# Loading the Gelu tables of the last layer behind the copy of the tokens, in a two-layer decoder on eight cores

## The chip, the cores and the metric

The kernel runs on one Trainium2 chip, on all 8 cores at once, with the same program on each core and no exchange between them. The time is the device time of the slowest core in microseconds (us). Three runs of the kernel before gave 150.19 us in the median (149.75 to 150.74).

Five engines of a core work beside each other, each through its own instruction list in order: TensorE (PE; its weight loads are shown apart, as PEld), VectorE (DVE), ScalarE (ACT), GpSimd (POOL) and SyncE (SP, which only issues transfers here). They wait for each other through semaphores.

## The reference, cut to what matters

The input is 32 sequences of 128 tokens with 128 features. Six blocks follow each other, each followed by a residual and a layer norm:

```python
x = _layernorm(x + _L0_attn_ref(x, ...))    # a selective state-space block
x = _layernorm(x + _L0_xattn_ref(x, ctx))   # cross attention, 1 head
x = _layernorm(x + _L0_ffn_ref(x, ...))     # 8 experts that choose tokens, gelu by tanh
x = _layernorm(x + _L1_attn_ref(x, ...))    # linear attention, 16 heads
x = _layernorm(x + _L1_xattn_ref(x, ctx))   # cross attention, 16 heads: softmax with exp
x = _layernorm(x + _L1_ffn_ref(x, ...))     # 6 experts, the best 2 for each token, exact gelu
```

The change touches the seam between the last two. The fifth block ends with `exp` of the scores, the product with the values, a division by the sums and a projection. The sixth is

```python
gate_logits = jnp.einsum('bsd,de->bse', x, Wg) + bg
topk_w, topk_idx = jax.lax.top_k(gate_logits, 2)
combine = ...                                   # softmax of the two, zero for the other four
h = jax.nn.gelu(jnp.einsum('bsd,edh->ebsh', x, W1) + b1, approximate=False)
y = jnp.einsum('ebsh,ehd->ebsd', h, W2) + b2
out = jnp.einsum('ebsd,bse->bsd', y, combine)
```

with 6 experts of 256 hidden features.

## The kernel before, in words

**Tiling.** Each core has 4 sequences. They form two lanes, 0 and 1, of two sequences (256 tokens) each. Both lanes go through the same steps, each with its own buffers and its own four banks of accumulators, and half a stage apart, so that an engine has work of the one lane while the other waits. Weights stay in on-chip memory and are all there long before the last block.

**Order.** Every engine has a list of steps (`run("act", [...])`, `run("pe", [...])` and so on) and a string of turns in `TURNS`, which says for each step in a row which lane goes next. The order of each engine's instructions is thus written out by hand. An engine that waits holds up all that stands behind the wait in its list. In TensorE's string letters stand for filler products on a constant tile.

**Tables of ScalarE.** ScalarE needs the table set of a function loaded ahead of it. `with_table(func)` (line 1334) issues a load (line 1338) when the set that was loaded last lacks the function, at the place in the instruction list where it is called; it waits for no semaphore. `Copy` and `Identity` go with any set, so most copies call nothing. `Exp` and `Tanh` share a set, and `Gelu` and `Tanh` share another.

**The seam.** ScalarE's list runs there as follows; the number after the stroke is the lane:

`x_p 4..7/1` (the last four `exp` of lane 1, line 1491), `e_xt/0` (copies the turned tokens of lane 0 from their bank to `T`, by `move`, line 1353), `x_sum/1` (copies the sums of lane 1's attention, line 1497), `e_gelu(0)/0` (the first gelu of lane 0, two activations, line 1518), `x_at/1` (a copy, line 1353), `e_gelu(1)/0`, `e_gelu(2)/0`, `e_tanh/0`, and so on.

TensorE's list at the same place is `x_values(2)/1` (line 803), `e_xt/0` (turns the tokens of lane 0, line 430), `x_values(3)/1` (line 803, waits for the last `exp` of lane 1), `e_gates/0` (gate scores, line 441, waits for the copy `e_xt/0`), `e_up(0)/0` first half (line 851), `x_rows/1` (line 814, waits for `x_sum/1`), `e_up(0)/0` second half, `e_up(1)/0`, `x_at/1` (line 430), `e_up(2)/0` (waits for the first gelu of lane 0 to have read its bank), and from there the products of both lanes' experts, lines 851 and 870, to the end.

`x_sum/1` waits for `x_values(3)/1`, and `e_gelu(0)/0` for both halves of `e_up(0)/0`. On VectorE the division of lane 1 (`x_div/1`, line 1249) waits for `x_rows/1` and stands ahead of lane 0's ranking of the gate scores.

The functions that the diff touches:

Of the kernel before, what the change touches and what calls it, by code (L numbers as in the profile page):

```python
# [19 lines left out]
ACT = mybir.ActivationFunctionType  # L20
# [154 lines left out]
def decoder(nc, x, ctx_t, mask, w, out):  # L175
# [5 lines left out]
    with stack:  # L181
# [1149 lines left out]
        def _(act):  # L1331
            now = [None]

            def with_table(func, name=None):

                if now[0] is None or func not in TABLES[now[0]]:
                    now[0] = name or next(n for n, functions in TABLES.items() if func in functions)
                    act.preload_act_table_set(now[0])  # L1338
# [9 lines left out]
            def move(dst, k, step, produced, bias=None, scale=1.0, rows=P, cols=W):  # L1348

                def moved(g):  # L1350
                    act.wait_ge(*at(g, produced))
                    kw = {} if bias is None else {"bias": bias}
                    act.activation(dst(g), bank[g][k][0:rows, 0:cols], ACT.Identity if bias is not None else ACT.Copy,  # L1353
                                   scale=scale, **kw).then_inc(sig(step, g), 1)
                return moved
# [143 lines left out]

            def e_xt(g):  # L1500

                with_table(ACT.Gelu)
                move(t_of, 1, "e_xt_sb", "e_xt")(g)

            def e_tanh(g):
# [5 lines left out]
            def e_gelu(e):  # L1511
# [21 lines left out]
                x_p(0), x_p(1), x_p(2), x_p(3), x_p(4), x_p(5), x_p(6), x_p(7),  # L1533
                x_sum, move(tile_of(3), 1, "x_at_sb", "x_at"),
                e_xt,
                e_gelu(0), e_gelu(1), e_gelu(2), e_tanh, e_gelu(3),
                e_gelu(4), e_gelu(5),
# [161 lines left out]
```

## Time and profile before

| | |
|---|---|
| median of 3 runs | 150.19 us (149.75 to 150.74) |
| the profiled execution | 149.59 us |
| its span, first to last instruction, slowest core (core 4) | 147.7 us; the eight cores lie between 146.6 and 147.7 us |
| granted TensorE clock, mean of each core | 0.993 to 0.998 of full speed |
| busy share on core 4 | PE 89%, PEld 63%, DVE 64%, ACT 48%, POOL 20% |
| table loads on ACT | 9 |

The times in the rows count from the span's start. A row of the timeline merges neighbouring instructions of one line (x2, x4); its second column is the time from the start of the first to the end of the last. What stands in brackets is how long the engine was idle before it and what ended that.

### The profile page before, as it was taken

The page shows a single profiled execution, that of the slowest core. Times are in us where ns is not written, and L with a number is a line of the kernel's source. Part 1 is how long each engine was busy: PE and PEld are TensorE (multiplying, and loading weights), DVE is VectorE, ACT ScalarE, POOL GpSimd, SP SyncE. Part 2 cuts the span into 40 slices and gives each one's busy share as a digit, 9 for nine tenths or more (in the row PEclk, how much of TensorE's full clock was granted, in tenths as well). Part 3 has the DMA queues.
Part 4 walks back from the last instruction along what each step waited for, and adds up shares of the span by engine and source line. Part 5 has one row for each costly group of instructions (what it writes and reads, how often), then busy time and mean ns, then how long its engine had stood idle before and what let it go on. Part 6 is the DMA issues. An engine that isn't in the chain of part 4 may idle for free.

```text
span 147.7 us, 3136 instructions; the slowest of 8 cores (146.6 to 147.7 us)
## 1 busy us (share of the span) xinstructions
PE 132.2 (89%) x1202; PEld 93.2 (63%) x1212; DVE 93.9 (64%) x323; ACT 70.4 (48%) x156; POOL 30.2 (20%) x50
## 2 busy tenths in 40 slices
PE   6979996999989989999999998998899699999950
PEld 2465445676354666876776595575556487998950
DVE  2549999858587468444375578985835077633692
ACT  3058978481111693245703444129739673473200
POOL 0420914974410400122001500100003001000011
PEclk9999999999999999999999999999999999999999
DMA  5899999956500000000000000000000000000002
GB/s 82 217 378 304 351 309 345 330 200 159 154 7 4 0 0 0 7 0 4 0 4 0 2 0 4 0 0 4 4 4 4 0 0 0 2 4 0 0 0 71
DMA packets 4758, 10.93 MB, mean 74 GB/s; under 512 B 514, under 2 KB 3528, under 8 KB 4360
## 3 DMA queue, kind: packets, MB, share of 16 engines
q1 hardware_dynamic: 4744, 10.74, 23.7%
q8 instruction: 9, 0.15, 0.4%
q14 instruction: 5, 0.04, 0.1%
HBM read 9.66 MB, written 1.05 MB: 72 GB/s over the span
## 4 chain that ended last, share of the span: by engine, by line
PE 59%; DVE 25%; ACT 7%; issue 5%; POOL 2%; POOLq 0%; DVEq 0%; ACTq 0%
PE bank L851 7%; DVE sm L912 6%; PE bank L870 6%; PE bank L659 6%; PE bank L411 4%; PE bank L738 3%; DVE A L977 3%; PE bank L430 3%; PE bank L630 3%; PE bank L448 3%; PE bank L435 2%; PE bank L423 2%; PE bank L642 2%; POOL sm L1554 2%; ACT L1338 2%
## 5 line engine op out<-in xcount | busy, mean ns | idle before, releaser
L1554 POOL TENSOR_TENSOR sm<-mv,neg_half 128x2 f32<-128x2 f32 x12 | 8.3, 695 | 76.2 <-DVE mv L920 76.1
L423 PE MATMUL bank<-warm 128*128 128x512 bf16 x65 | 17.7, 380 | 0.4 <-DVE sm L1197 0.2
L1518 ACT ACTIVATE HF<-bank,w_shapes 128x256 f32<-128x256 f32 x24 | 9.7, 479 | 10.3 <-PE bank L851 7.6
L912 DVE TENSOR_REDUCE sm<-bank 128x4 f32<-128x512 f32 (+2 forms) x20 | 11.0, 603 | 3.9 <-PE bank L761 2.1
L851 PE MATMUL bank<-T,w_mixture 128*128 128x256 f32 x48 | 12.7, 387 | 0.0
L870 PEld LDWEIGHTS bank<-w_mixture,HF 128*128 128x128 f32 x96 | 12.2, 192 | 0.4
L870 PE MATMUL bank<-w_mixture,HF 128*128 128x128 f32 x96 | 12.4, 276 | 0.0
L1338 ACT ACT_TABLE_LOAD x9 | 11.5, 1283 | 0.9 <-PEq L1692 0.7
L1353 ACT ACTIVATE A<-bank 128x256 f32<-128x256 f32 (+1 forms) x12 | 4.4, 382 | 15.0 <-PE bank L430 7.0
L423 PEld LDWEIGHTS bank<-warm 128*128 128x128 bf16 x75 | 7.2, 100 | 5.8 <-ACT sm L1429 0.4
L1353 ACT ACTIVATE T<-bank 128x256 f32<-128x256 f32 x10 | 3.8, 384 | 14.5 <-PE bank L430 14.5
L936 DVE TENSOR_SCALAR X<-R,mv,sm 128x128 f32<-128x128 f32 x24 | 7.5, 356 | 3.8 <-POOL sm L1554 3.7
L1310 DVE SCALAR_TENSOR_TENSOR R<-bank,sm,R 128x128 f32<-128x128 f32 x24 | 7.0, 344 | 3.4 <-PE bank L870 2.9
L659 PE MATMUL bank<-w_choice_down,HID 128*32 128x128 f32 x256 | 9.0, 276 | 0.0
L851 PEld LDWEIGHTS bank<-T,w_mixture 128*128 128x128 f32 x48 | 8.2, 190 | 0.8
L630 PE MATMUL bank<-w_choice,A 128*64 128x256 f32 x64 | 8.0, 387 | 0.3
L1160 DVE COPY HID<-bank 128x512 f32<-128x512 f32 x8 | 5.4, 684 | 3.4 <-PE bank L642 3.3
L659 PEld LDWEIGHTS bank<-w_choice_down,HID 128*32 128x32 f32 x256 | 6.4, 109 | 1.7 <-issue 1.2
L411 PE MATMUL bank<-warm 128*128 128x512 bf16 x13 | 5.7, 632 | 1.2 <-DVE warm L903 1.2
L1583 POOL TENSOR_SCALAR PT<-w_shapes,sm 128x128 f32<-128x128 f32 x8 | 4.2, 536 | 10.3 <-issue 10.3
L1481 ACT ACTIVATE QS<-bank 112x512 bf16<-112x512 f32 x8 | 4.1, 600 | 4.4 <-PE bank L738 4.4
L630 PEld LDWEIGHTS bank<-w_choice,A 128*64 128x64 f32 x64 | 4.3, 136 | 2.8 <-DVE HID L1160 0.7
(220 smaller groups left out, 271.0 us busy)
## 6 DMA issues: line engine op xcount, KB each, us to landing
w_choice<-in_w_choice SPq DMA_DIRECT2D x1, 2064.0 KB, 12.0
w_choice_down<-in_w_choice_down SPq DMA_DIRECT2D x1, 2048.0 KB, 17.9
w_mixture<-in_w_mixture SPq DMA_DIRECT2D x1, 1552.0 KB, 24.0
KS<-k_parts SPq DMA_DIRECT2D x4, 192.0 KB, 3.1
w_select<-in_w_select SPq DMA_DIRECT2D x1, 672.0 KB, 19.8
k_parts<-KPART SPq DMA_DIRECT2D x4, 128.0 KB, 2.6
w_cross<-in_w_cross SPq DMA_DIRECT2D x1, 384.0 KB, 6.4
A<-in_x SPq DMA_DIRECT2D x2, 128.0 KB, 3.6
```

The lines of the kernel that those rows point to most:

```text
L411: mm(bank[1][0][:], dense[:, 0:P], dense, start=True, stop=True)
L423: mm(bank[g][k][:], dense[:, 0:P], dense, start=True, stop=True)
L630: last = mm(bank[g][1 - p % 2][rows, hidden], tokens, w1[:, e, hidden], start=True, stop=True, skip_group_check=True)
L659: last = mm(bank[g][3 - half][32 * q:32 * q + 32, b * P:(b + 1) * P], HID[g][:, 2 * half + q // 2, spot:spot + CAP], w2[:, 4 * half + q, f ...
L851: last = mm(bank[g][e % 2][:, f * W:(f + 1) * W], we1[:, e, f * P:(f + 1) * P], flat(T[g]), start=True, stop=True)
L870: last = mm(bank[g][3 - e % 2][:, b * P:(b + 1) * P], HFW[g][:, e % 4, f * W + b * P:f * W + (b + 1) * P], we2[:, e, f, :], start=(f == 0) ...
L912: return dve.tensor_reduce(out_, in_, AX.X, op, negate=negate)
L936: dve.tensor_scalar(X[g][:, b, :], R[g][:, b, :], mv[g][:, b, 0:1], sm[6][g][:, b:b + 1], ALU.subtract, ALU.mult).then_inc(sig(f"n{n}_row{ ...
L1338: act.preload_act_table_set(now[0])
L1353: act.activation(dst(g), bank[g][k][0:rows, 0:cols], ACT.Identity if bias is not None else ACT.Copy, scale=scale, **kw).then_inc(sig(step, ...
L1518: act.activation(HFW[g][:, e % 4, f * W:(f + 1) * W], bank[g][e % 2][:, f * W:(f + 1) * W], ACT.Gelu, bias=piece["b1"][:, FT1 * e + f:FT1 ...
L1554: pool.tensor_tensor(sm[6][g][:, 0:GB], mv[g][:, :, 1], neg_half[:], ALU.pow)\
```

## The change: what it does

`e_xt` of ScalarE no longer asks for the set of `Gelu` ahead of its copy. The first call that asks for it is then the one in `e_gelu(0)` of lane 0, which stands behind `x_sum/1`.

```diff
             def e_xt(g):
 
-                with_table(ACT.Gelu)
                 move(t_of, 1, "e_xt_sb", "e_xt")(g)
```

`e_gelu` is as before: `with_table(ACT.Gelu)`, then its waits, then two activations. The number of loads stays at 9, and so does the order of all other instructions on every engine.

## Rows read from the trace of the kernel before

**Rows 1.** The page, part 1: busy time, share and instructions of each engine.

```profile
PE 132.2 (89%) x1202; PEld 93.2 (63%) x1212; DVE 93.9 (64%) x323; ACT 70.4 (48%) x156; POOL 30.2 (20%) x50
```

**Rows 2.** Chain of waits, 114 to 141 us: start, duration, what held the chain.

```profile
114.30 0.59 ACT HT L1491
...
114.91 1.28 ACT L1338
...
116.20 0.39 ACT T L1353
116.59 0.14 issue
116.73 0.58 PE bank L441 x4
...
119.80 0.98 PE bank L851 x4
...
137.08 3.58 PE bank L870 x32
```

**Rows 3.** Busy time of the engines in two stretches, with the granted clock.

```profile
114.90:117.30 2.40, 1.22 (x21) 0.98 (x22) 0.00 (x0) 2.15 (x3) 0.00 (x0) 1.00 0.00 0
117.30:140.70 23.40, 23.40 (x159) 21.16 (x159) 13.28 (x54) 10.50 (x28) 0.70 (x1) 1.00 0.00 1
```

**Rows 4.** Timeline around the seam: start, duration, engine, line, operation.

```profile
114.29 0.44 PE L430 MATMUL bank<-w_first,X 128*128 128x128 f32 x2
114.91 1.28 ACT L1338 ACT_TABLE_LOAD   x1
...
114.94 0.65 PE L803 MATMUL bank<-HT,VS 128*32 128x128 f32 x16 [0.21 <-ACT HT L1491]
116.20 0.38 ACT L1353 ACTIVATE T<-bank 128x256 f32<-128x256 f32 x1
116.48 0.59 ACT L1497 ACTIVATE A<-bank 128x512 f32<-128x512 f32 x1
116.70 0.52 PEld L441 LDWEIGHTS bank<-w_mixture,T 128*128 128x128 f32 x4 [1.38 <-issue]
116.73 0.58 PE L441 MATMUL bank<-w_mixture,T 128*128 128x6 f32 x4 [1.14 <-ACT T L1353]
...
117.47 0.58 PEld L814 LDWEIGHTS bank<-w_first,A 128*128 128x128 f32 x4
...
118.75 0.84 ACT L1518 ACTIVATE HF<-bank,w_shapes 128x256 f32<-128x256 f32 x2 [1.68 <-PE bank L851]
...
119.64 0.73 PEld L851 LDWEIGHTS bank<-T,w_mixture 128*128 128x128 f32 x4
...
119.83 0.38 ACT L1353 ACTIVATE A<-bank 128x256 f32<-128x256 f32 x1 [0.24 <-PE bank L430]
```

**Rows 5.** Timeline, the same steps of lane 0, 8 us earlier.

```profile
106.56 0.64 PE L803 MATMUL bank<-HT,VS 128*32 128x128 f32 x16
...
107.27 0.60 ACT L1497 ACTIVATE A<-bank 128x512 f32<-128x512 f32 x1 [0.99 <-PE bank L803]
107.92 0.31 PEld L814 LDWEIGHTS bank<-w_first,A 128*128 128x128 f32 x3 [0.46 <-ACT A L1497]
```

**Rows 6.** Timeline of ScalarE: two other table loads with their neighbours.

```profile
0.74 1.28 ACT L1338 ACT_TABLE_LOAD   x1 [0.74 <-PEq L1692]
7.43 0.28 ACT L1343 ACTIVATE w_gram<-bank 128x128 f32<-128x128 f32 x1 [5.41 <-PE bank L413]
...
12.08 0.47 ACT L1365 ACTIVATE T<-bank,w_first 128x256 f32<-128x256 f32 x1 [0.56 <-PE bank L430]
12.57 1.28 ACT L1338 ACT_TABLE_LOAD   x1
```

**Rows 7.** Timeline of ScalarE on core 0: the first gelu of lane 0.

```profile
117.70 0.84 ACT L1518 ACTIVATE HF<-bank,w_shapes 128x256 f32<-128x256 f32 x2 [1.68 <-PE bank L851]
```

## The prediction, made before the changed kernel ran

> **What bounds the kernel now.** I read the busy shares first: TensorE is the fullest engine, at 89% of the span, and ScalarE stands at 48% [rows 1]. A load on ScalarE can therefore only count where TensorE stands still for it. The chain of waits shows whether it does. Around 115 us the chain leaves TensorE and runs over ScalarE: the last `exp` of lane 1 ends at 114.89, the table load takes 1.28 us, the copy of lane 0's tokens 0.39, then the gate products begin at 116.73 [rows 2]. From there on the chain is TensorE without a break until 140.66 (137.08 + 3.58) [rows 2], and the windows say the same: 23.40 us busy out of 23.40 between 117.30 and 140.70, against 1.22 out of 2.40 in the stretch before, with the granted clock at 1.00 of full speed (2.4 GHz) in both [rows 3]. So the load lies on the path to the end, in a hole of a stage that TensorE otherwise fills. Whatever TensorE saves in this hole moves all that follows, unless the load, at its new place, makes a new hole.
>
> The timeline sizes the hole. `x_values(3)/1` runs from 114.94 to 115.59, and the gate products, which wait for the copy, follow 1.14 us later [rows 4]. That 1.14, not the load's 1.28, is the most the change can give: the last `exp` must release `x_values(3)/1` in any case, the order on TensorE stays, and nothing ahead of 114.89 moves.
>
> **The change part by part.**
>
> *Taken away: the load ahead of the copy.* The turned tokens are in their bank at 114.73 (114.29 + 0.44) [rows 4], so the copy has nothing left to wait for when the last `exp` ends. It starts at 114.91 at the latest, where the load started, and ends at 115.29 (0.38 long) [rows 4]. In the kernel before, the first weights of the gates began to load 0.12 us behind the copy's end (116.58 to 116.70) [rows 4]; now that is 115.41, while `x_values(3)/1` still runs. TensorE's own work then comes last: the gates start at about 115.59 instead of 116.73. Saved: **1.14 us**.
>
> *Moved with it: `x_sum/1`.* It stood behind load and copy and began at 116.48 [rows 4]. Now it waits for `x_values(3)/1`. In lane 0 the same copy began 0.07 us behind the same product (106.56 + 0.64 = 107.20, to 107.27) [rows 5], so I put it at 115.66 to 116.26, 0.82 us earlier than before. Its reader, `x_rows/1`, loaded its first weights at 117.47 [rows 4]; moved by 1.14 that is wanted at 116.33. In lane 0 this load began 0.05 us behind `x_sum` (107.87 to 107.92) [rows 5], here 116.31. It just fits; by the slower 0.12 of the gates it would be 116.38, late by 0.05. I take 0.04 off for this: the gain is **1.10 us**.
>
> *Added: the load between `x_sum/1` and the first gelu.* The load carries no wait, and the wait of the gelu stands behind it. ScalarE was idle for 1.68 us at this place [rows 4], which is the cover. A load begins 0.02 us behind the activation ahead of it (12.08 + 0.47 = 12.55, to 12.57) [rows 6], so here at 116.28, and is done at 117.56. The gelu began at 118.75 [rows 4]; moved by 1.10 it is wanted at 117.65. So the load is covered with **0.09 us to spare**. Behind it on ScalarE stand the gelus, `x_at/1` and `e_tanh/0`, and TensorE's `e_up(2)/0` waits for the first gelu. If the cover were gone altogether, the load's full 1.28 us would stand ahead of that gelu. A small miss costs little: TensorE was busy with `x_at/1` until 119.80 [rows 2], while the gelu ended at 119.59, so a gelu late by 0.1 or so is still met by other work, and at worst the lateness passes through one to one.
>
> *What does not change.* No transfer and no step of SyncE or GpSimd is issued or passed; ScalarE's instructions are the same in number. VectorE's `x_div/1` and all behind it follow `x_rows/1` and shift with it.
>
> **Weighing a rule against the rows.** From the start of the load to the start of the next activation took 1.29 us (114.91 to 116.20), and between the `exp` and the load lie 0.02 us [rows 2, 4]: the switch costs the load and nothing beside it. The Trainium skill, "ScalarE: Activation LUTs", section "What ACT_TABLE_LOAD costs", adds to each load a drain of about 1.38 us, 2.66 us in all. By that figure, as an estimate, the load in its new place would run out of its cover and the first gelu would begin at 118.94, later than before. The rows speak against it, so the sum keeps 1.28; the rival is below.
>
> **The sum.** The profiled execution took 149.59 us around a span of 147.7; the median of the runs is 150.19, 0.60 higher. All eight cores run the same list, and core 0 shows the same 1.68 us ahead of its first gelu [rows 7], so the slowest core gains what core 4 gains: 149.59 - 1.10 = 148.49 for that execution, and 150.19 - 1.10 = **149.1 us** for the median, 0.7% less. The bounds of the unknown steps are 1.14 (all fits) and about 1.0 (`x_rows/1` late by 0.05 and the gelu by another 0.1).
>
> **Rivals.**
>
> *Part of the hole stays* (chance 0.07). If the gates' weights cannot load beside `x_values(3)/1`, one weight load and its release stand in the open: 0.52 / 4 + 0.12 = 0.25 us [rows 4], and with the 0.04 the gain is 0.85: 149.3. For it speaks that no row shows the gates directly behind `x_values`; against it, that weight loads run ahead of products wherever TensorE is full (21.16 us of weight loads beside 23.40 of products) [rows 3].
>
> *The load waits for the gelu's release* (0.03; slower than before). If ScalarE held the load until what stands behind it can go, the load would begin at 117.65 and the gelu at 118.95 (1.28 and twice 0.01), 0.20 later than before. Then `e_up(2)/0`, whose weights loaded 0.05 behind the end of the gelu (118.75 + 0.84 = 119.59, to 119.64) [rows 4], comes 0.2 late and pushes the full stage: 150.4. It decides once the load begins later than about 117.45 (119.59 - 0.84 - 1.30); I expect 116.28. Against it: the first load of the program ran at 0.74 although the activation behind it did not start before 7.43 [rows 6].
>
> *A switch costs twice the load here* (0.03). If the activations around the new place must empty first, as they need not at the old place, by a time as long as the load again, the gelu starts at 116.28 + 2.56 = 118.84, 0.1 later than before: 150.3. The rows above count against it.
>
> *The load ends up where it was* (0.01): 150.2, no change. Which load is issued where follows from the order of the calls in the list, so I give it little.
>
> **How the numbers follow.** The forecast has 0.83; 0.03 remain for what I don't see. The time is that of the forecast, 149.1. The runs of before lie 0.44 below and 0.55 above their median, so the forecast alone spans 148.6 to 149.7. The range goes a little below this, to 148.4, and up to 150.0, which takes in the rival with part of the hole; the three that end at 150.2 to 150.4 are left out. About 1% is what a measurement of this kernel can tell from no change: 148.69 and 151.69. The largest gain that the hole allows, 1.14 us, is 0.76%, so faster by over 1% needs a disturbance of the measurement: 0.09. Slower by over 1% has no mechanism among the cases: 0.03. Within 1%: 0.88.
>
> **What would show it right or wrong.** In the profile after, the gates should start within 0.1 us of the end of `x_values(3)/1`, with the idle time of 1.14 gone; the load should stand between `x_sum/1` and the first gelu, starting at about 116.3; the idle time of ScalarE ahead of that gelu should shrink to at most 0.1; the chain should pass from `exp` to `x_values(3)/1` and gates without touching the load; and TensorE should be as full from there on as before, the end coming 1.1 us sooner. The prediction is wrong if the first gelu starts later than 117.8, if the load starts later than `x_sum/1` ends, or if a new idle stretch appears on TensorE ahead of `e_up(2)/0`.

## The result, and the profile after

The changed kernel takes **148.39 us** in the median (148.34 to 149.03, 4 runs) against 150.23 for the kernel before (149.75 to 150.74): a ratio of 0.9879 with a 95% interval of 0.9835 to 0.9923. That is 1.84 us less, where 1.10 was forecast, and 148.39 lies 0.01 us under the lower edge of the forecast's range, 148.4. More than the interval of one comparison can say comes out of the traces and the experiments below. (Executions in which some cores run nearly all the way at a granted clock of 0.81 to 0.87 take some 13 us longer and are left out of every median, count and ratio here, and the ratios also leave out those that took over 1.5% more than the fastest of their kernel.)

The profiled execution took 149.03 us, its slowest core (core 2) 147.1. The timeline of this core around the seam, to be laid beside [rows 4] (lines behind the edit are lower by one):

```profile
115.36 0.39 ACT L1353 ACTIVATE T<-bank 128x256 f32<-128x256 f32 x1
...
115.52 0.64 PE L803 MATMUL bank<-HT,VS 128*32 128x128 f32 x16 [0.21 <-ACT HT L1491]
...
116.10 0.61 PE L441 MATMUL bank<-w_mixture,T 128*128 128x6 f32 x4
116.24 0.60 ACT L1497 ACTIVATE A<-bank 128x512 f32<-128x512 f32 x1 [0.49 <-PE bank L803]
...
116.85 1.28 ACT L1338 ACT_TABLE_LOAD   x1
116.88 0.56 PEld L814 LDWEIGHTS bank<-w_first,A 128*128 128x128 f32 x4
...
118.15 0.84 ACT L1517 ACTIVATE HF<-bank,w_shapes 128x256 f32<-128x256 f32 x2
...
119.04 0.73 PEld L851 LDWEIGHTS bank<-T,w_mixture 128*128 128x128 f32 x4
```

What to see: the row of the gates (L441) has no idle time in brackets any more. The load stands between the sums (L1497) and the first gelu (L1517), and the gelu has no idle time either: the load ends at 118.13 and the gelu starts at 118.15. The 1.68 us that ScalarE waited there [rows 4] are gone: part went with the hole, the rest holds the load.

The chain of waits of the same core no longer touches the load:

```profile
114.88 0.60 ACT HT L1491
115.48 0.04 issue
115.52 0.64 PE bank L803 x16
116.17 0.54 PE bank L441 x4
...
119.20 0.98 PE bank L851 x4
...
136.48 3.58 PE bank L870 x32
```

From the end of the last `exp` to the end of the last row shown, where the chain leaves TensorE, it is now 140.06 - 115.48 = 24.58 us; in [rows 2] it was 140.66 - 114.89 = 25.77. So **1.19 us** went out of this path. The windows (duration, then busy time and instructions of PE, PEld, DVE, ACT and POOL, then the granted clock) say where: the stage behind the seam is as full as in [rows 3], and the stretch before it has lost its hole.

```profile
115.48:117.24 1.76, 1.72 (x24) 1.42 (x25) 0.00 (x0) 1.25 (x3) 0.00 (x0) 1.00 0.00 0
117.24:140.06 22.82, 22.82 (x157) 20.69 (x155) 13.26 (x53) 11.38 (x29) 0.70 (x1) 1.00 0.00 1
```

The stretch from lane 1's last `exp` to the span's end can be read for each core, and it is the best measure of what the change did, because the 114 us ahead of it differ by up to 1.7 us between cores and executions (113.81 to 115.48 in this execution alone):

| kernel, profiled execution | last `exp` to the end, each of the 8 cores | first gelu behind the last `exp` |
|---|---|---|
| before | 32.74 to 32.82 us | 3.87 us |
| after | 31.57 to 31.65 us | 2.68 us |

All eight cores gained 1.14 to 1.19 us here. The other 0.7 us of the 1.84 must come from elsewhere.

### The profile page after: what moved, and what is told of

It is laid out like the page before. It is cut to its first block, busy times and chain, and to the rows that moved or that the text cites. A ratio compares the mean times of both kernels' runs of the same rounds, so it can differ in the third digit from the quotient of the medians.

```text
span 147.1 us, 3136 instructions; the slowest of 8 cores (145.5 to 147.1 us)
## 1 busy us (share of the span) xinstructions
PE 132.2 (90%) x1202; PEld 92.9 (63%) x1212; DVE 93.8 (64%) x323; ACT 70.5 (48%) x156; POOL 30.2 (21%) x50
## 4 chain that ended last, share of the span: by engine, by line
PE 55%; DVE 25%; ACT 5%; DMA 5%; issue 4%; POOL 2%; SPq 1%; POOLq 1%; DVEq 0%
PE bank L851 7%; DVE sm L912 6%; PE bank L870 6%; PE bank L659 6%; DMA A<-in_x 5%; PE bank L738 3%; DVE A L977 3%; PE bank L430 3%; PE bank L423 3%; PE bank L630 3%; PE bank L448 3%; PE bank L642 2%; DVE st L917 2%; POOL sm L1553 2%; PE bank L435 2%
## 5 line engine op out<-in xcount | busy, mean ns | idle before, releaser
L1517 ACT ACTIVATE HF<-bank,w_shapes 128x256 f32<-128x256 f32 x24 | 9.7, 478 | 8.6 <-PE bank L851 5.9
```

Of the source, the lines that this page charges most:

```text
L1517: act.activation(HFW[g][:, e % 4, f * W:(f + 1) * W], bank[g][e % 2][:, f * W:(f + 1) * W], ACT.Gelu, bias=piece["b1"][:, FT1 * e + f:FT1 ...
```

## The experiments

**E1 and E2: both kernels again, with more runs.** No edit.

> The kernel before once more, against itself, to see how far the median of a kernel moves when nothing changed. Both theories: ratio 1.00. What counts is the spread: if the profiled execution's stretch from the last exp of lane 1 to the span's end is again 32.8 us, and the stretch ahead of it differs by up to 1 us between cores and executions, then a median of a few runs can be off by some 0.5 us through the front of the program alone.

> The changed kernel once more, with more rounds. Theory A (the whole gain is the hole at the seam): the stretch from the last exp of lane 1 to the end is 31.6 us on every core against 32.8 before, and with more runs the ratio settles near 0.992 (1.19 us of 150.2). Theory B (the change moved something else too, since the first comparison gave 0.988): the ratio stays near 0.988 and some stretch ahead of the seam is shorter by about 0.6 us on all cores in all executions.

E1 gave a ratio of 1.0 (0.9954 to 1.0045). E2 gave 0.99 (0.9812 to 0.9988), between the ratios of the two theories and too wide to choose, and from the last `exp` to the end 31.55 to 31.63 us on all cores, so theory A's number for the path holds. Theory B finds nothing ahead of the seam: lane 1's last `exp` ends at 113.58 to 114.89 us on the cores of the three profiles of the kernel before (with E1 and E9) and at 113.41 to 115.48 in the two of the changed one. But E1 showed what theory A has no room for. Seven of its cores need 32.73 to 32.83 us for the stretch behind it; core 6 needs **34.35**. It has the longest span although it came to the seam early, and its mean clock is lower (core, span, clock):

```profile
core 0: 147.6 us, clock 0.997
...
core 6: 148.2 us, clock 0.987
```

Its windows show where the clock went (columns as above; the clock is the third figure from the end):

```profile
114.00:116.00 2.00, 0.86 (x19) 0.62 (x19) 0.00 (x0) 1.99 (x3) 0.00 (x0) 1.00 0.00 0
116.00:117.00 1.00, 1.00 (x9) 0.90 (x9) 0.00 (x0) 0.06 (x1) 0.00 (x0) 1.00 0.00 0
117.00:120.00 3.00, 3.00 (x11) 2.35 (x10) 2.30 (x11) 0.84 (x2) 0.00 (x0) 0.50 0.00 0
120.00:121.00 1.00, 1.00 (x6) 0.92 (x5) 0.31 (x2) 0.59 (x2) 0.00 (x0) 0.79 0.00 0
121.00:130.00 9.00, 9.00 (x57) 7.88 (x56) 5.56 (x24) 4.28 (x13) 0.70 (x1) 1.00 0.01 3
```

Behind the hole (TensorE is busy for 0.86 of 2.00 us between 114 and 116) the granted clock falls to 0.50, which is 1.2 GHz, at 117, while TensorE is full again, and comes back before 121. Six products of lane 0's experts take 2.77 us there, and the same six 1.46 on core 0, whose clock stayed at 1.00 (first core 6, then core 0):

```profile
117.18 2.77 PE L851 MATMUL bank<-T,w_mixture 128*128 128x256 f32 x6
117.98 1.46 PE L851 MATMUL bank<-T,w_mixture 128*128 128x256 f32 x6
```

Against the median of the other seven, 32.76, the fall costs this core 34.35 - 32.76 = 1.6 us. The Trainium skill, "TensorE: Matmul & The Clock Gate", section "What's actually happening", says that a gate sets the array's clock by how busy TensorE has been lately; the rows agree in that the fall stands behind the hole.

The time is that of the slowest of eight cores, so one fallen core is enough. Over all executions of the kernel before that came with E1, E5 and E9, 72 of 456 cores (16%) had a mean clock of 0.988 or less, and 47 of 57 executions had at least one such core. The two groups of cores lie apart, at 0.983 to 0.987 and at 0.992 or more, and in each of the 47 executions the slowest core is one of the low group. The median time of these 47 is 150.43 us, that of the ten without one 149.50, that of all 57 150.32. Of the changed kernel's 64 cores none fell below 0.989. This is theory D, which the next experiments test: **the hole has a second price, the clock behind it**. (Mean clocks of 0.989 and 0.990 do occur in the changed kernel; core 4 of its profile is one, with 1.00 up to 143.7 us and 0.50 from there, where TensorE has no work left, and its stretch is 31.65 like the others.)

**E3: no load at the seam.** The last layer's gelus become `Tanh`, whose set is there already: eight loads in place of nine. The kernel then leaves out the gelu that the reference asks for.

```diff
-                    with_table(ACT.Gelu)
+                    with_table(ACT.Tanh)
...
-                                       ACT.Gelu, bias=...
+                                       ACT.Tanh, bias=...
```

> The six gelus of the last layer computed as tanh, which the set already loaded for exp holds, so that the load at the seam is gone (the last layer's values are then other ones). Theory A (the load is wholly covered in the changed kernel): time and stretch from the last exp to the end as in the changed kernel, 31.6 us, and the first activation of lane 0's experts starts at the same distance from the products ahead of it. Theory C (the load still costs, as no idle time is left between it and the first gelu): the stretch is shorter than 31.6, by up to 1.3 us.

Measured: 31.54 to 31.61 us on the eight cores, first activation of lane 0's experts 2.68 us behind the last `exp`, both as in the changed kernel; the ratio to before is 0.9885 (0.9825 to 0.9946). Timeline of ScalarE on core 7:

```profile
115.57 0.60 ACT L1497 ACTIVATE A<-bank 128x512 f32<-128x512 f32 x1 [0.49 <-PE bank L803]
117.49 0.84 ACT L1517 ACTIVATE HF<-bank,w_shapes 128x256 f32<-128x256 f32 x2 [1.32 <-PE bank L851]
```

The cover is 1.32 us wide. In the changed kernel 1.31 us lie between the end of the sums (116.84) and the gelu (118.15), 1.28 of them the load. The load there costs nothing, with nothing to spare. Theory C falls.

**E4: the load one place earlier, ahead of lane 1's sums.**

```diff
             def x_sum(g):
+                if g == 1:
+                    with_table(ACT.Gelu)
                 act.wait_ge(counted["x_pv"][g], 2 * GB)
```

> The load one place earlier than in the changed kernel: behind the copy of the tokens, ahead of lane 1's sums. Theory A: the gates still start right behind the last value product, but the sums end 0.8 us later, the turning of lane 1's rows waits for them (weights loaded at 0.82 us later than in the changed kernel), and the stretch from the last exp to the end is 32.4 us: about 0.4 us better than before, 0.8 worse than the changed kernel. Theory B and a rival by which only the place ahead of the copy of the tokens costs anything: 31.6, as in the changed kernel.

Measured: 32.23 to 32.40 us, more than half way back to before, as theory A said (it put 32.4); ratio 0.9921 (0.9883 to 0.996). Core 7:

```profile
115.04 1.28 ACT L1338 ACT_TABLE_LOAD   x1
...
116.34 0.60 ACT L1499 ACTIVATE A<-bank 128x512 f32<-128x512 f32 x1
116.98 0.42 PEld L814 LDWEIGHTS bank<-w_first,A 128*128 128x128 f32 x4 [0.87 <-ACT A L1499]
116.99 0.66 PE L814 MATMUL bank<-w_first,A 128*128 128x128 f32 x4 [0.47 <-ACT A L1499]
```

The place right behind the sums matters: one step earlier, the rows of lane 1 wait and TensorE idles for 0.47 us. None of its 72 cores had a mean clock of 0.988 or less.

**E5: the kernel before, its hole filled.** Four filler products (the letters `c`) behind the last value products of lane 1; the load stays ahead of the copy.

```diff
-        "1001000e10fff0ffff01c0111d111010010001..."
+        "1001000e10fff0ffff01c0111d11101cccc0010001..."
```

> The kernel before, with the load where it was, and four of the kernel's own filler products on TensorE in the hole between lane 1's last value products and lane 0's gates (about 0.9 us of work in 1.14 us). The path is the same, so all theories expect 32.8 us from the last exp to the end on a core whose clock stays up. Theory D (the hole did not only cost its 1.14 us, but lets TensorE's granted clock fall to half behind it on some cores, 35 of 224 core executions of before, and the slowest of eight cores then carries it): no core with the fall, no core above about 147.9 us, time about 149.5, some 0.5 to 0.9 us below the kernel before. Theory A (the hole's length is all): falls and times as before, 150.2 to 150.8.

Measured: 32.74 to 32.82 us on all eight cores of the profile, so the path is before's to a few hundredths. Yet the kernel is faster: ratio **0.9936 (0.9896 to 0.9977)**, median 149.48, no core of 64 at 0.988 or less, none above 147.8 us. In the same comparison 19 of 128 cores of the kernel before had fallen. Core 6:

```profile
115.01 0.55 PEld L423 LDWEIGHTS bank<-warm 128*128 128x128 bf16 x4 [0.20 <-issue]
115.24 0.81 PE L423 MATMUL bank<-warm 128*128 128x512 bf16 x3 [0.16 <-issue]
...
116.22 0.58 PE L441 MATMUL bank<-w_mixture,T 128*128 128x6 f32 x4 [0.17 <-ACT T L1353]
```

Of the four products three have a row. The gates still wait for the load and the copy (0.17 us where it was 1.14), so nothing is gained on the path; useless products alone bring 149.48, the time of the kernel before in executions where no core fell (149.50). Theory D's first half holds.

**E6 and E10: the hole without a load.** In the changed kernel a useless copy stands where the load stood before.

```diff
             def e_xt(g):
+                if g == 0:
+                    act.wait_ge(*loaded("choice"))
+                    act.activation(HFW[0][:].rearrange("p a n -> p (a n)")[:, 0:1600],
+                                   wt["choice"][:, 0:1600], ACT.Copy)
                 move(t_of, 1, "e_xt_sb", "e_xt")(g)
```

> The changed kernel, with a copy of 1600 weights columns (about 1.5 us, its result is read by nobody) on ScalarE ahead of the copy of the tokens, where the load stood before. Both theories: the hole of about 1.1 us on TensorE is back, and the stretch from the last exp to the end is 32.8 us, though no table is loaded in it. Theory D: the clock falls again behind the hole on about one core in six, and the time is 150.2 to 150.8. If the load itself did it (rival): no core falls, about 149.5.

> The hole of 1.1 us with a useless copy in the place of the load, one more profiled execution. Theory D: as in the kernel before, about one core in six with the clock at 0.5 behind the hole, 34.1 to 34.4 us from the last exp to the end, others 32.8. Rival (the load does it): none.

Core 2 of E6:

```profile
114.47 1.54 ACT L1503 ACTIVATE HF<-w_choice 128x1600 f32<-128x1600 f32 x1
...
116.42 0.58 PE L441 MATMUL bank<-w_mixture,T 128*128 128x6 f32 x4 [1.15 <-ACT T L1353]
```

The hole is 1.15 us, and in E10's profile all cores need 32.75 to 32.85 us. The ratio of E6 to before is 0.9984 (0.9934 to 1.0034): the gain is gone though the load is not in the hole. In E6, 8 of 48 cores (17%) had fallen, in E10's one execution none of 8, where one was to be expected. It is the hole, not the load.

**E7 and E11: the load behind the gelu's wait,** as the rival in the prediction had it.

```diff
-                    with_table(ACT.Gelu)
                     act.wait_ge(counted["e_up"][g], e + 1)
+                    with_table(ACT.Gelu)
```

> The load of the changed kernel behind the wait of the first gelu, as the rival in the prediction had it: no cover at all. The gelu starts 1.30 us later than in the changed kernel, 3.97 us behind the last exp; TensorE, which has 0.16 us of other work, waits about 1.15 us ahead of the third expert's products; from the last exp to the end 32.75 to 32.9 us, as in the kernel before. Theory D adds: the hole is as long as before's, so the clock may fall there as well, on about one core in six.

> The load behind the wait of the first gelu, with more executions: 32.9 us from the last exp to the end again. The hole of 1.13 us stands here ahead of the third expert's products, 3.3 us later than before's. Theory D, in the form that any hole of this length does it: about one core in six has a mean clock of 0.988 or less. If the place counts too: none, as in the first 16 core executions, and about 149.6 us.

Measured: gelu 3.96 us behind the last `exp`; 32.84 to 33.11 us from that `exp` to the end in E7 and 32.83 to 32.97 in E11, about 0.1 more than before. Core 2 of E7:

```profile
117.33 1.28 ACT L1338 ACT_TABLE_LOAD   x1 [1.31 <-PE bank L851]
...
118.62 0.84 ACT L1517 ACTIVATE HF<-bank,w_shapes 128x256 f32<-128x256 f32 x2
...
119.52 1.13 PE L851 MATMUL bank<-T,w_mixture 128*128 128x256 f32 x4 [1.13 <-ACT HF L1517]
```

An uncovered load costs all that the change gave. But theory D in its widest form fails here: the hole is as long (1.13 us), and of 80 cores none fell, where 17 of 96 did in the kernel before beside E11. The ratio of E11, 0.9974 (0.9946 to 1.0002), fits before's path without the falls, though its interval also holds no change. This hole lies 3.0 us further on, behind a stretch in which TensorE was full. So the length of a hole alone does not decide; which feature of the stretch ahead does was not tried.

**E8: the load later by one copy.**

```diff
+                    if e == 0 and g == 0:
+                        act.wait_ge(*at(0, "e_xt_sb"))
+                        act.activation(HFW[0][:, 3, 0:W], flat(T[0]), ACT.Copy)
                     with_table(ACT.Gelu)
                     act.wait_ge(counted["e_up"][g], e + 1)
```

> The changed kernel with one more copy of 256 columns ahead of the load, so that load and first gelu come about 0.3 us later. If nothing is left of the cover, as the changed kernel's profile shows, the gelu is 0.3 us late; TensorE's slack ahead of the third expert (0.16 us) takes a part: 0.15 to 0.3 us more from the last exp to the end, 31.75 to 31.9. If cover were left: 31.6. Theory D: a hole this short leaves the clock up on all cores.

Measured: gelu at 2.96 to 2.97, 0.28 later; 31.85 to 31.91 us, 0.27 more on average than the changed kernel; ratio to before 0.9908 (0.9876 to 0.9939). Core 6:

```profile
117.85 0.84 ACT L1520 ACTIVATE HF<-bank,w_shapes 128x256 f32<-128x256 f32 x2
...
118.75 0.73 PEld L851 LDWEIGHTS bank<-T,w_mixture 128*128 128x128 f32 x4 [0.37 <-ACT HF L1520]
```

No cover was left, and the lateness goes through to the end one to one; the 0.16 us of slack that the expectation saw on TensorE took nothing off it. No core fell.

**E9: the kernel before once more.** No edit.

> The kernel before, one more profiled execution, to see more cores with the fall stretch by stretch. Theory D: about one core in six (one of the eight, by chance none or two) has its clock at 0.5 of full speed from about 3.1 us behind the last exp of lane 1 for about 3.3 us, and 34.1 to 34.4 us from that exp to the end; the others 32.8. Theory A: no stretch of these cores differs.

Core 5 fell, the other seven did not: 34.33 us against 32.74 to 32.91. Its windows:

```profile
116.00:117.00 1.00, 1.00 (x8) 0.90 (x9) 0.00 (x0) 0.26 (x1) 0.00 (x0) 1.00 0.00 0
117.00:118.00 1.00, 1.00 (x7) 0.91 (x6) 0.41 (x2) 0.00 (x0) 0.00 (x0) 0.65 0.00 0
118.00:119.00 1.00, 1.00 (x3) 0.73 (x3) 0.93 (x5) 0.59 (x2) 0.00 (x0) 0.50 0.00 0
119.00:120.00 1.00, 1.00 (x4) 0.69 (x3) 0.86 (x5) 0.24 (x1) 0.00 (x0) 0.50 0.00 0
120.00:121.00 1.00, 1.00 (x6) 0.89 (x5) 0.41 (x3) 0.46 (x2) 0.00 (x0) 0.65 0.00 0
121.00:122.00 1.00, 1.00 (x9) 0.95 (x8) 0.00 (x0) 1.00 (x4) 0.00 (x0) 1.00 0.00 0
```

The same picture as core 6 of E1. These two are the only fallen cores with a clock of 1.00 around the fall that a profile shows stretch by stretch; the others are counted by their mean clock.

The traces also show what sets these two apart. TensorE starts each execution slow: on core 6 of E1 its constant-tile products at line 411 go from 634 to 379 ns around 4.37 us, where the trace's record of a granted clock of 1.00 begins. From this rise to the end of lane 1's last `exp` it is 109.50 us on core 6 of E1 and 109.42 on core 5 of E9. On the other 36 cores that show the hole at a clock of 1.00 (in the profiles of before, E1, E9 and E10 and six cores of E6) it is 107.70 to 109.34, and none of them fell. So which core falls goes with the time of its first rise. With two falls that is a pattern and not a test, and it needs the hole at the seam: cores at 109.47 to 109.95 in E7 and E11 and at 110.04 in E5 kept their clock.

## Why the prediction was right, and where it was not

*The path.* Right in kind, 0.08 us short. The gates were to start at the end of the last value products; they start 0.06 us ahead of it (116.10 against 116.16), since in the profile the rows of neighbouring products overlap, so the hole of 1.14 gave 1.18 to the next product. The sums were put 0.07 us behind the value products and stand 0.08 behind them (116.16 to 116.24). The 0.04 taken off for the rows of lane 1 was not needed: their weights load from 116.88, 1.36 us behind the start of the value products, where the wish was 1.39 (116.33 - 114.94).

*The cover.* The load was said to fit with 0.09 us to spare. It fits with nothing to spare: E3 measures the cover at 1.32 us, and the load with its neighbours' distances fills 1.31. The larger gain on the path used up what was left. The claim that other work would meet a part of the lateness was wrong: in E8 a gelu 0.28 us late cost 0.27. The rows of the kernel before spoke against it already, as the weights of `e_up(2)/0` load at 119.64 there, 0.05 behind the end of the gelu, and not at the 119.80 that the prediction took from the chain [rows 4].

*The rule weighed.* The switch costs the load alone: 116.84 to 116.85 ahead of it, 118.13 to 118.15 behind it. The drain that the Trainium skill adds ("ScalarE: Activation LUTs", section "What ACT_TABLE_LOAD costs") appears in no row, neither at the old place nor at the new one.

*The rivals.* The load did not wait for the gelu's release, and E7 shows what that would have cost: 0.1 us more than before on the path, where the prediction put 0.2. No part of the hole stayed.

*The step that failed* is the one that called the largest gain 1.14 us and said that faster by over 1% needed a disturbance of the measurement. The ratio came out at 0.9879, with 0.99 inside its interval. The prediction priced the hole as time on one core whose clock it had read as 1.00 [rows 3], and passed over the 0.60 us between the profiled execution (149.59) and the median. All eight cores of that execution were at 0.993 or more, so it held no fall; in most executions a core does fall behind the hole, and the slowest core sets the time. By the medians above the two parts are: without falls 149.50 to 148.39, 1.1 us by the path, and from the 150.32 of all 57 executions to 149.50, 0.8 us by the falls that 47 of them had. Together that is 1.9, against 1.84 measured. E5, which takes away the falls and leaves the path, and E11, which leaves a path like before's and has no falls, show the second part by itself at 0.64% and 0.26%, with wide intervals, E11's reaching to no change; its size is less sure than its being there.

## What to carry to other kernels

A table load that waits for nothing belongs where its engine idles anyway and behind the copies that the fullest engine waits for; measure the idle time there against the load, because the cover here was 1.32 us for a load of 1.28 and a single copy more was paid in full. Where a kernel runs on several cores and its median lies above the profiled execution, look at the mean clock of each core in every execution before calling the difference noise: a hole on TensorE can cost its length on all cores and the clock behind it on some.

## What the runs showed of the hardware that was not expected

Behind TensorE's idle time of 1.14 us at the seam its granted clock fell from 1.00 to 0.50 for about 3.4 us on some cores of an execution, while TensorE was full again, at a price of 1.5 to 1.6 us each (E1, E9). A hole of 1.13 us a few microseconds later, behind a full stretch, did this on none of 80 cores, and a hole of 0.47 us at the seam (E4) on none of 72. What sets the two long holes apart stays open. Among the cores with the hole at the seam, the two that fell are those whose clock had first risen longest before it (109.42 and 109.50 us ahead of the last `exp`, against at most 109.34).
